# Cross attention's 257th key: last values times last probabilities formed on POOL and added by two identity matmuls

**Profiler page.** One profiled execution on the slowest core, in us unless ns is written; L12 is line 12 of the kernel. 1 busy time (PEld: TensorE's weight loads), 2 busy tenths in 40 slices (PEclk: granted clock), 3 DMA queues, 4 the chain that ended last, 5 costly groups with the idle time before them and its releaser, 6 DMA issues.

```text
span 1407.1 us, 31547 instructions
## 1 busy us (share of the span) xinstructions
PE 1158.2 (82%) x12823; PEld 887.3 (63%) x12824; DVE 639.4 (45%) x1206; ACT 474.9 (34%) x1431; POOL 227.4 (16%) x463
## 2 busy tenths in 40 slices
PE   6999998788784499957999998989986999418990
PEld 4777776666663366634777776878763788317870
DVE  3666666345746122214666665333333254422222
ACT  2556554355542011102565564022220243201110
POOL 3111112344321200022111110200002000041114
PEclk9999998889985599987999998799998686558995
DMA  3111113960021100111111114000007800001113
GB/s 125 47 40 39 44 42 85 341 214 3 2 80 32 37 27 30 37 38 50 39 39 47 40 40 151 1 5 9 7 4 246 270 1 1 1 35 51 56 47 91
DMA packets 56228, 87.70 MB, mean 62 GB/s; under 512 B 7340, under 2 KB 36517, under 8 KB 55824
## 3 DMA queue, kind: packets, MB, share of 16 engines
q1 hardware_dynamic: 50880, 71.25, 16.2%
q0 software_dynamic: 5232, 14.78, 3.5%
HBM read 72.29 MB, written 14.42 MB: 62 GB/s over the span
## 4 chain that ended last, share of the span: by engine, by line
PE 74%; DVE 9%; ACT 5%; issue 5%; POOL 4%; DMA 2%; POOLq 0%; SPq 0%; ACTq 0%; DVEq 0%
PE bank L329 8%; PE bank L339 8%; PE bank L364 5%; PE bank L2108 4%; PE bank L1856 4%; PE bank L2452 4%; PE bank L1874 4%; PE bank L386 3%; PE bank L354 3%; PE bank L2441 3%; PE bank L381 2%; PE bank L2113 2%; PE bank L2145 2%; PE bank L1366 2%; ACT work L1505 2%
## 5 line engine op out<-in xcount | busy, mean ns | idle before, releaser
L452 ACT ACTIVATE big<-bank,softmax_max 128x257 f32<-128x257 f32 x256 | 120.2, 482 | 95.1 <-DVE softmax_max L519 95.0
L329 PE MATMUL bank<-big,xw 128*128 128x256 f32 x512 | 137.7, 392 | 0.0
L339 PE MATMUL bank<-xw,big 128*128 128x256 f32 x512 | 121.1, 379 | 0.0
L525 DVE COPY big<-bank 128x512 f32<-128x512 f32 x128 | 88.5, 691 | 48.9 <-PE bank L364 48.8
L329 PEld LDWEIGHTS bank<-big,xw 128*128 128x128 f32 x512 | 87.3, 190 | 30.9 <-issue 24.0
L339 PEld LDWEIGHTS bank<-xw,big 128*128 128x128 f32 x512 | 92.6, 190 | 10.9
L364 PE MATMUL bank<-consts,big 128*128 128x128 f32 x512 | 82.4, 284 | 4.9 <-DVE big L525 4.8
L519 DVE TENSOR_REDUCE softmax_max<-bank 128x4 f32<-128x1028 f32 x64 | 78.0, 1219 | 6.2 <-PE bank L354 6.2
L364 PEld LDWEIGHTS bank<-consts,big 128*128 128x128 f32 x512 | 59.5, 143 | 32.8 <-DVE big L525 25.5
L534 DVE TENSOR_TENSOR big<-big,softmax_inverse 128x1028 f32<-128x1028 f32 x64 | 78.6, 1229 | 2.2
L274 POOL TENSOR_TENSOR big<-big,consts 128x32 f32<-128x32 f32 x64 | 16.3, 255 | 377.2 <-DVE big L534 377.2
(11 more groups left out here) (303 smaller groups left out, 2115.1 us busy)
## 6 DMA issues: line engine op xcount, KB each, us to landing
big<-in_ctxT SPq DMA_DIRECT2D x64, 257.0 KB, 2.7
big<-in_L_ffn_w SPq DMA_DIRECT2D x16, 1024.0 KB, 12.4
big<-in_L_ffn_w1T SPq DMA_DIRECT2D x8, 1024.0 KB, 14.3
big<-in_L_ffn_w2T SPq DMA_DIRECT2D x8, 1024.0 KB, 12.2
scratch_in<-zeros POOLq DMA_DIRECT2D x2, 1280.0 KB, 15.0
work<-scratch_in SPq DMA_DIRECT2D x16, 160.0 KB, 2.4
scratch_out<-work POOLq DMA_DIRECT2D x16, 160.0 KB, 2.4
big<-in_L_attn_Wkv SPq DMA_DIRECT2D x1, 2048.0 KB, 10.8
```

The costliest lines, as they stand in the source:

```text
L329: t = eng.matmul(bank_k[:, m], wk[:, k, m * P:(m + 1) * P], ctxT[b % 2][:, k, 0:2 * P], start=k == 0, stop=k == DK - 1)
L339: t = eng.matmul(bank_v[:, c], ctxT[b % 2][:, k, c * P:(c + 1) * P], wv[:, k], start=k == 0, stop=k == DK - 1)
L452: t = eng.activation(probs[b % 2][:, r], bank_s[:, r], ACT.Exp, bias=neg_max[:, b % 2, r:r + 1], accum_out=row_sum[:, b % 2, r:r + 1])
L525: eng.tensor_copy(probsT[:, c], bank_pT).then_inc(pT_ready, 1)
```

**Old kernel.**

- median of 3 runs: 1401.18 us
- the profiled execution's own time: 1408.85 us
- its span: 1407.1 us
- mean granted TensorE clock: 0.871
- PE busy: 1158.2 us (82%), 12823 instructions
- weight loads busy (PEld): 887.3 us (63%)
- DVE busy: 639.4 us (45%)
- ACT busy: 474.9 us (34%)
- POOL busy: 227.4 us (16%)
- chain that ended last: PE 74%, DVE 9%, ACT 5%, issue 5%, POOL 4%, DMA 2%

**Task.**

```python
def _L0_xattn_ref(query, key, value, Wq, bq, Wk, bk, Wv, bv, Wo, bo):   # key = value = ctx_1024, (32, 257, 256)
    Q = (query @ Wq + bq).reshape(B, NQ, 16, 16).transpose(0, 2, 1, 3)
    K = (key @ Wk + bk).reshape(B, 257, 16, 16).transpose(0, 2, 1, 3)
    V = (value @ Wv + bv).reshape(B, 257, 16, 16).transpose(0, 2, 1, 3)
    attn = softmax(einsum('bhqd,bhkd->bhqk', Q, K) / sqrt(16))
    out = einsum('bhqk,bhkd->bhqd', attn, V)
    return out.transpose(0, 2, 1, 3).reshape(B, NQ, 256) @ Wo + bo
x = x + _L0_xattn_ref(_layernorm(x), ctx_1024, ctx_1024, ...)
...
x = x + _L1_xattn_ref(_layernorm(x), ctx_1024, ctx_1024, ...)
```

**Patch.** The last values are projected once per sequence (32 rows) and not once per sequence and group. DVE copies them out of PSUM, the SP queue stores them to DRAM and loads them back with each row broadcast over 64 partitions, one load per feature half, ahead of the third context load. POOL zeroes the heads of the other parity in place. Inside the loop POOL multiplies a sequence's last values by its last probabilities into a 128 x 128 tile with queries on the partitions; TensorE adds that tile, transposed by an identity as the moving operand, as the first matmul of each half of `bank_oT`. The transpose of `zlast`, DVE's copy of it, and the eight matmuls per sequence are gone. `row_parity` is built from `vmask` as `parity` is from `qmask`.

```diff
--- before.py
+++ after.py
...
@@ -158,10 +159,10 @@
         def cross_attention(L, weights, x_before, weights_before):
 
             PAIRS = HEADS // 2
-            (ctx_a, ctx_b, kt_a, kt_b, v_all, p_a, p_b, probsT, qbd_a, qbd_b, z_a, z_b, zt_a, zt_b, last_ctx, klast,
-             last_rep, vlast, odd_a, odd_b) = carve(
+            (ctx_a, ctx_b, kt_a, kt_b, v_all, p_a, p_b, probsT, qbd_a, qbd_b, z_a, z_b, last_ctx, klast,
+             vlast_rows, vlast, odd_a, odd_b) = carve(
                 big, [DK * CTX] * 4 + [3 * 2 * D] + [GROUPS * CTX] * 2 + [2 * GROUPS * P] + [DK * 2 * SEQ] * 2
-                + [32] * 2 + [P] * 2 + [DK * SEQS] * 2 + [DK * P, 4 * D] + [DK * SEQ] * 2)
+                + [P] * 2 + [DK * SEQS] * 2 + [D, SEQS * P] + [DK * SEQ] * 2)
             ctxT = [t.rearrange("p (k n) -> p k n", k=DK) for t in (ctx_a, ctx_b)]
             kT = [t.rearrange("p (m n) -> p m n", m=DK) for t in (kt_a, kt_b)]
             v = v_all.rearrange("p (i c n) -> p i c n", i=3, c=2)
...
@@ -169,10 +170,8 @@
             probsT = probsT.rearrange("p (c r n) -> p c r n", c=2, r=GROUPS)
             qbd = [t.rearrange("p (m a q) -> p m a q", m=DK, a=2) for t in (qbd_a, qbd_b)]
             zlast = [z_a, z_b]
-            zlastT = [zt_a, zt_b]
             last_ctx, klast = (t.rearrange("p (k s) -> p k s", k=DK) for t in (last_ctx, klast))
-            last_rep = last_rep.rearrange("p (k s i) -> p k s i", k=DK, i=GROUPS)
-            vlast = vlast.rearrange("p (s h n) -> p s h n", s=4, h=PAIRS)
+            vlast = vlast.rearrange("p (s n) -> p s n", s=SEQS)
             odd_part = [t.rearrange("p (m q) -> p m q", m=DK) for t in (odd_a, odd_b)]
             neg_max, row_sum, inv_sum = (t[:, 0:2 * GROUPS].rearrange("p (i g) -> p i g", i=2)
                                          for t in softmax_rows)
...
@@ -232,6 +230,15 @@
                 x_before(eng)
                 eng.dma_start(last_ctx, io["ctx_lastT"].rearrange("(k p) s -> p k s", p=P)).then_inc(last_loaded, 16)
                 for b in range(SEQS):
+                    if b == 2:
+                        rows_x = io["scratch_x"][0:SEQS]
+                        eng.wait_ge(vlast_ready, since(vlast_ready) + 1)
+                        eng.dma_start(rows_x, vlast_rows[0:SEQS]).then_inc(vlast_kept, 16)
+                        eng.wait_ge(vlast_kept, since(vlast_kept) + 16)
+                        for m in range(DK):
+                            eng.dma_start(vlast[m * 64:(m + 1) * 64],
+                                          rows_x[:, m * P:(m + 1) * P].unsqueeze(0).broadcast_to([64, SEQS, P])) \
+                               .then_inc(vlast_spread, 16)
                     if b > 1:
                         eng.wait_ge(v_done, since(v_done) + b - 1)
                     eng.dma_start(ctxT[b % 2], io["ctxT"][b]).then_inc(ctx_loaded[b % 2], 16)
...
@@ -242,16 +249,13 @@
                 eng.wait_ge(var_ready, since(var_ready) + 1)
                 eng.tensor_tensor(rstd[:], vareps[:], minus_half[:], ALU.pow).then_inc(rstd_ready, 1)
 
-                eng.wait_ge(last_loaded, since(last_loaded) + 16)
-                for k in range(DK):
-                    eng.tensor_copy(last_rep[:, k], last_ctx[:, k].unsqueeze(2).broadcast_to([P, SEQS, GROUPS])) \
-                       .then_inc(last_spread, 1)
                 if L == "L0x":
                     setup_ready(eng, L)
-                    for par in range(2):
-                        eng.tensor_tensor(parity[:, par:par + 1], const("qmask")[:, par:par + 1],
-                                          const("qmask")[:, par + 2:par + 3], ALU.add).then_inc(parity_ready, 1)
-                eng.wait_ge(parity_ready, 2)
+                    for to, name in ((parity, "qmask"), (row_parity, "vmask")):
+                        for par in range(2):
+                            eng.tensor_tensor(to[:, par:par + 1], const(name)[:, par:par + 1],
+                                              const(name)[:, par + 2:par + 3], ALU.add).then_inc(parity_ready, 1)
+                eng.wait_ge(parity_ready, 4)
 
                 eng.wait_ge(norm_ready, since(norm_ready) + TILES)
                 setup_ready(eng, L)
...
@@ -270,18 +274,25 @@
                 def spread_last(b):
                     eng.wait_ge(weights_ready, since(weights_ready) + b + 1)
                     if b > 1:
-                        eng.wait_ge(zT_done, since(zT_done) + b - 1)
+                        eng.wait_ge(pv_done, since(pv_done) + b - 1)
                     eng.tensor_tensor(
-                        zlast[b % 2].rearrange("p (i g) -> p i g", g=GROUPS),
-                        probs[b % 2][:, :, CTX - 1].unsqueeze(1).broadcast_to([P, 8, GROUPS]),
-                        const("own_batch")[:, 8 * b:8 * b + 8].unsqueeze(2).broadcast_to([P, 8, GROUPS]),
+                        zlast[b % 2].rearrange("p (r n) -> p r n", r=GROUPS),
+                        vlast[:, b].rearrange("p (r n) -> p r n", r=GROUPS),
+                        probs[b % 2][:, :, CTX - 1].unsqueeze(2).broadcast_to([P, GROUPS, 2 * HD]),
                         ALU.mult).then_inc(z_ready, 1)
 
                 eng.wait_ge(klast_ready, since(klast_ready) + 1)
                 eng.wait_ge(qT_ready, since(qT_ready) + 4)
                 build_qbd(0)
+                build_qbd(1)
+                eng.wait_ge(vlast_spread, since(vlast_spread) + 16 * DK)
+                by_head = vlast.rearrange("p s (r a d) -> p (s r) a d", a=2, d=HD)
+                for par in range(2):
+                    eng.tensor_scalar(by_head[:, :, par], by_head[:, :, par], row_parity[:, par:par + 1], None,
+                                      ALU.mult).then_inc(vlast_masked, 1)
+                eng.wait_ge(vlast_masked, since(vlast_masked) + 2)
                 for b in range(SEQS):
-                    if b + 1 < SEQS:
+                    if 0 < b < SEQS - 1:
                         build_qbd(b + 1)
                     spread_last(b)
 
...
@@ -305,13 +316,10 @@
                                            featT[:, k, half * 512:half * 512 + 512], start=k == 0, stop=k == DK - 1)
                         t.then_inc(q_done, 1)
 
-                eng.wait_ge(last_spread, since(last_spread) + DK)
+                eng.wait_ge(last_loaded, since(last_loaded) + 16)
                 eng.wait_ge(featT_ready, since(featT_ready) + 4)
-                for s in range(4):
-                    for k in range(DK):
-                        eng.matmul(bank[0:32, s // 2, (s % 2) * D:(s % 2) * D + D],
-                                   last_rep[:, k, 8 * s:8 * s + 8].rearrange("p s i -> p (s i)"), wv[:, k],
-                                   start=k == 0, stop=k == DK - 1)
+                for k in range(DK):
+                    eng.matmul(bank[0:SEQS, 0, 0:D], last_ctx[:, k], wv[:, k], start=k == 0, stop=k == DK - 1)
                 for m in range(DK):
                     for k in range(DK):
                         t = eng.matmul(bank[:, 2, m * SEQS:(m + 1) * SEQS], wk[:, k, m * P:(m + 1) * P],
...
@@ -364,22 +372,17 @@
                         t = eng.transpose(bank_pT[:, r], probs[b % 2][:, r, c * P:(c + 1) * P], ident)
                     t.then_inc(pT_done, 1)
 
-                def transpose_last(b):
+                def weigh(b):
                     eng.wait_ge(z_ready, since(z_ready) + b + 1)
                     if b > 0:
                         eng.wait_ge(oT_ready, since(oT_ready) + b)
-                    eng.transpose(bank_zT, zlast[b % 2], ident).then_inc(zT_done, 1)
-
-                def weigh(b):
-                    eng.wait_ge(zT_ready, since(zT_ready) + b + 1)
                     eng.wait_ge(v_ready, since(v_ready) + b + 1)
                     eng.wait_ge(pT_ready, since(pT_ready) + 2 * b + 2)
                     for m in range(DK):
                         both = slice(m * 64, (m + 1) * 64)
                         to = [bank_oT[r * SEQ:(r + 1) * SEQ, m].rearrange("p a q -> p (a q)") for r in range(GROUPS)]
-                        for r in range(GROUPS):
-                            eng.matmul(to[r], vlast[0:32, b // 8, m * GROUPS + r], zlastT[b % 2][0:32, both],
-                                       start=True, stop=False, skip_group_check=True)
+                        eng.matmul(bank_oT[:, m].rearrange("p a q -> p (a q)"), zlast[b % 2], ident[:, both],
+                                   start=True, stop=False, skip_group_check=True)
                         for c in range(2):
                             for r in range(GROUPS):
                                 h = m * GROUPS + r
...
@@ -502,12 +504,8 @@
                     eng.tensor_scalar(qT[:, m, half * 512:half * 512 + 512], bank[:, 4 + n, :], col(f"{L}_bq", m),
                                       HD ** -0.5, ALU.add, ALU.mult).then_inc(qT_ready, 1)
                 eng.wait_ge(last_done, since(last_done) + 1)
-                eng.tensor_tensor(vlast[0:32].rearrange("p s (m r) n -> p (s m) r n", m=DK),
```

(21 more changed lines are left out.)

**Predicted.** The prediction took the loop to be bound by TensorE. Two layers of 9 us stall less 2.7 us projection, less 4 us in the loop, gave +9 us, so 1410 us, range 1394 to 1426.

**After the run.** Run time went up by 1.5%.

The changed kernel takes 1422.67 us (median of 19 runs, 1412.97 to 1432.60) against 1402.44 us before (19 runs, 1388.62 to 1414.28): a ratio of 1.0152, 95% interval 1.0121 to 1.0184. It is some 20 us slower. The profiled execution has a span of 1424.3 us; before it was 1407.1.

The account below looks back on a forecast made before the run.

Parts of the forecast that it names:

- The loop is bound by TensorE and gains 0.06 us a sequence: Inside the loop over sequences: PE time alone counts, and cheaper PE work saves 0.06 us each, over 64 sequences 4 us.
- The projection ahead of the loop gives back 2.7 us a layer: Ahead of each layer's loop: sixteen matmul records for the last values, 3.64 us, become four, 2.7 us less on PE's path.
- Store 2 us, spread 12 to 14 us: Ahead of the first weighing: storing last values in DRAM takes 2 us, spreading them as 2 MB 12 to 14 us.
- Masks 6.5 us, at most 9.9: On POOL before the first weighing: two masks of 2048 elements a partition take 6.5 us, at most 9.9.
- TensorE (PE) stalls about 9 us a layer: At each layer's first weighing: PE waits about 9 us for the spread and masked last values.
- one chain, spread and masks: Before the first weighing: copy, store, spread and masks together about 23 us, against 14 us until the weighing wants them.

**Why the prediction held its direction and missed its size.**

The prediction was +9 us to 1410 us, in a range of 1394 to 1426. The kernel took 1422.67 us, 20 us above the kernel before: the direction and the range held, and the forecast loss is about half of the measured one.

The main cause of the slower time is the new path at the start of each layer's loop: last values to DRAM, 2 MB spread back over 128 partitions, masks on POOL that zero the heads of the other parity, and only then the first weighing (TensorE's first products of probabilities and values), which moved from 18.6 to 29.7 us after the last values' first matmul, in both layers. With that path taken out, the loop and the shorter projection kept, the kernel took 1393.86 us against 1404.2 for the kernel before, a ratio of 0.988 (interval 0.980 to 0.996). Counted to the output projection, the two layers' stretches are 449.6 us before, 473.6 in the changed kernel, and 441.6 without the path.

- **The loop is bound by TensorE and gains 0.06 us a sequence.** The size is right: 6.61 us became 6.54. The full-width matmuls were priced from rows with a full 128x128 weight and 32 or 128 columns. TensorE is busy without a gap from 62 to 200 us, though the chain that ended last now runs over ACT, DVE and POOL there, and which of them sets the 6.54 us wasn't separated. Over a whole loop up to the output projection the gain was 0.9 and 1.5 us with the new path taken out, against the 2 us a layer of the forecast; the missing part lies at the loop's ends and was not separated.
- **The projection ahead of the loop gives back 2.7 us a layer.** Right: 1.05 us in place of 3.64, and with the new path taken out the first weighing came 2.8 us sooner after the last values' first matmul.
- **Store 2 us, spread 12 to 14 us.** About right: 1.5 and 14.2 us. While it ran, the 2 MB in 512-byte pieces moved at some 175 GB/s.
- **Masks 6.5 us, at most 9.9.** Too low: two masks of 128x2048 took 10.9 us, 5.44 each or 2.66 ns an element, above the 2.4 ns that was taken as a bound from a product of 640 elements. Read from another operation, it was none. The Trainium skill's GPSIMD Engine Reference, in the section "Elementwise — side-by-side cycle accounting", has about 2.6 cycles an element for a product or sum of two tensors; at the 1.2 GHz of its section "Specifications" that is an estimate of 4.4 us for 2048 elements. The mask, with one tensor and one factor a partition, measured 5.44, and the measurement decides.
- **TensorE (PE) stalls about 9 us a layer.** This is the term that was mis-sized. Measured: the first weighing is 11.1 us later although PE would have come to it 2.8 us sooner, 13.9 us in all. The forecast followed one chain, spread and masks. There were two: PE waited 9.0 us for the third context load, queued behind the 2 MB, which the forecast named but gave no price, and then 3.0 us for POOL. With the masks left out altogether the first weighing still came 27.0 and 25.9 us after the last values' first matmul in the two layers, against 15.8 without the new path: a stall of 11.2 and 10.1 us. In layer 0 that is 9.1 us of waiting and 2.1 us because the work behind the wait ran at half clock (6.8 us for what takes 4.7 without the path). So the context load by itself already costs more than the 9 us, and the masks add only the 2.7 and 3.7 us by which they outlast it; the 4.4 us by which they were taken too low could not have been saved in full. Over the two whole stretches the masks left out brought 11.1 us, not the 21.8 that they take (1410.26 us for the kernel against 1404.2); the context load put ahead of the spread, masks kept, made the kernel slower still (1433.07 us against 1404.2, the stretches 10.3 us longer than in the changed kernel); both together brought 11.6 us of the stretches (1413.86 us).
- **Nothing was allowed for the clock.** After the waits TensorE ran at half clock for some us. In the changed kernel the granted clock was 0.50 from 38 to 46 us and 0.51 from 54 to 56, and the first sequence after the first weighing took 8.2 us where later ones take 6.54, 1.7 us a layer. With the masks left out and the context load ahead of the spread, TensorE waited 6.7 us and the clock was 0.57 from 43 to 55 us; matmuls without use put into the wait held it at 1.00 and shortened the two layers' stretches by 4.4 and 2.9 us, though the whole kernel wasn't shown to be faster (1413.14 us). The Trainium skill's page TensorE: Matmul & The Clock Gate, in the section "What's actually happening", says that "the default state is throttled, and activity releases the throttle"; the changed kernel agrees, as its granted clock fell while TensorE stood still and was 1.00 again from 48 us, after work since 43.30.

Added up per layer: 13.9 us of stall and 1.7 of clock behind it, less 2.8 of projection and 0.9 to 1.5 of loop, are 11.3 to 11.9 us; counted to the output projection it was 12.2 and 11.9. The forecast had 9 less 2.7 less 2, some 4.3 us.

What stays open: the stretches grew by 24.0 us and the medians by 20. The rest of the kernel moved by several us from kernel to kernel. Median less the two stretches, it was longest (958.4 and 956.1 us, against 952.8 before and 949.1 in the changed kernel) in the two kernels whose waits had been filled with work; the profiled execution of the first of them contradicts this, with 949.7 us against 954.6 for the same kernel unfilled. Whether the granted clock later depends on the work done earlier wasn't isolated. Nor were the masks tried ahead of the store, on 32 rows, which would take them off POOL after the spread; as far as the kernel without masks shows (1410.26 us against 1404.2), that can bring some 11 us and no gain over the kernel before.

**What to carry to other kernels.**

A change that saves 0.07 us in each of 32 rounds can't carry a serial start-up of 27 us (from the last values' copy to the first weighing) unless as much independent work stands in front of the first use; write out when the first consumer wants its data and follow the new chain to it, layer by layer. Where two chains end close together, taking one away returns only the difference, so price both and the queue that they share. After a wait of several us, look in the trace for a stretch at half clock behind it, and add it.

**What the runs showed of the hardware.**

- TensorE's granted clock fell in the long waits from 1.00 to 0.50, from 2.4 to 1.2 GHz. TensorE stood still from 34.3 to 43.30 us; the granted clock was 0.75 in the window from 36 to 38 us and 0.50 in those from 38 to 46, so also in the first work after the wait, then 0.69 from 46 to 48 and 1.00 from 48. Four key records took 2.07 us at the low level and 1.13 at the full one. In the second wait, from 49.8 to 52.86 us, the clock stayed at 1.00, and fell only behind it, to 0.51 from 54 to 56. The windows in layer 0 of the changed kernel (from and to, length, busy us of PE, PEld, DVE, ACT and POOL with instructions, then the granted clock, the DMA share and GB/s):

```profile
36.00:38.00 2.00, 0.00 (x0) 0.00 (x0) 0.10 (x1) 1.02 (x4) 0.00 (x0) 0.75 1.20 176
38.00:40.00 2.00, 0.00 (x0) 0.00 (x0) 0.00 (x0) 0.00 (x0) 0.00 (x0) 0.50 1.23 180
...
44.00:46.00 2.00, 2.00 (x8) 1.62 (x7) 0.00 (x0) 0.00 (x0) 2.00 (x1) 0.50 0.00 0
46.00:48.00 2.00, 2.00 (x11) 1.69 (x10) 0.69 (x1) 0.31 (x1) 2.00 (x2) 0.69 0.00 0
48.00:50.00 2.00, 1.82 (x9) 1.26 (x8) 1.18 (x3) 1.59 (x7) 2.00 (x1) 1.00 0.00 0
50.00:52.00 2.00, 0.00 (x0) 0.00 (x0) 1.67 (x1) 0.45 (x1) 2.00 (x1) 1.00 0.44 131
52.00:54.00 2.00, 1.14 (x24) 0.91 (x28) 0.00 (x0) 0.00 (x0) 1.92 (x7) 1.00 0.00 1
54.00:56.00 2.00, 2.00 (x34) 1.07 (x34) 0.53 (x2) 0.65 (x2) 0.14 (x1) 0.51 0.00 0
```

- DVE was slower beside POOL in some executions of the same instruction. Its normalisation, 128x1028 with two operands in SBUF, takes 1.23 us alone. While the masks ran it took 2.97 us in layer 1 of the changed kernel and 1.98 in layer 0. In the changed kernel with its waits filled it took 3.94 us in layer 0; in layer 1 it kept its 1.23 us, and there POOL's two masks took 11.39 us in place of 10.9. The first line is of layer 1 of the changed kernel, the other two of layers 0 and 1 of the filled one:

```profile
689.77 2.97 DVE L528 TENSOR_TENSOR big<-big,softmax_inverse 128x1028 f32<-128x1028 f32 x1
...
48.40 3.94 DVE L536 TENSOR_TENSOR big<-big,softmax_inverse 128x1028 f32<-128x1028 f32 x1
...
696.01 1.23 DVE L536 TENSOR_TENSOR big<-big,softmax_inverse 128x1028 f32<-128x1028 f32 x1
```

The Trainium skill's GPSIMD Engine Reference, under "Specifications", has the SBUF interfaces shared with VectorE, with contention for DVE instructions of two SBUF inputs; these rows agree: in each execution beside the masks, one of the two engines took longer. In the changed kernel the slowing of DVE cost nothing: the product waited for the masks anyhow, and these took 10.87 us also in the kernel with the context load first, where DVE stood still beside them.
